# Attention and mixture-of-experts layer on one core: location weights made on eight partitions and spread through DRAM, and a first batch in halves and in another order

## The chip, the cores and the metric

The kernel is written in Bass for one core of a Trainium2 chip. Each engine runs its own instruction list: TensorE (PE) multiplies, VectorE (DVE), ScalarE (ACT) and GpSimd (POOL) work element by element, and SyncE (SP) mostly issues transfers; ACT and POOL issue some too. Engines wait for each other by semaphores, and a waiting instruction holds everything behind it on its engine. The metric is the device time of one execution in microseconds, lower is better.

## The reference, cut to what matters

The input has 8 batches of 1024 tokens of 128 features. A layer norm with per-batch scale and shift (made from the condition `c`) is followed by an attention without a softmax over raw scores: the score of two tokens is multiplied by a location weight, one over their distance (zero on the diagonal), then goes through tanh and exp.

```python
lw = 1.0 / (abs(i - j) + 1e-7) * (i != j)          # 1024 x 1024, same for all batches
h = layernorm(x) * (1 + ca) + sa
weights = exp(tanh(((h @ W + b) @ h.T) * lw)) * (1 - eye)
x = x + ga * (weights / (weights.sum(-1) + 1e-7)) @ h
h = layernorm(x) * (1 + cb) + sb
x = x + gb * (top2_of_8_experts(h) + shared_expert(h))
```

## The kernel before, in words

A token of a batch sits at partition p and group g (8 p + g), so a batch is 128 partitions by G = 8 groups, and the attention of a batch has eight steps t = 0 to 7. The attention phase runs the batches one behind another with work of the batch ahead and the batch behind between the steps; the experts follow. Each engine's order is written out by hand in functions that bear the same names on every engine: `first_batch` for batch 0, `second_batch` for batch 1, `batch` for the middle ones.

In step t of a batch PE makes `scores` (L1742, two halves of 512 columns, three float32r products each: L1731 to L1733), DVE's `weigh` multiplies them by a slice of the location weights `lw` (L1168), ACT's `weights` takes tanh and exp (L838, L840), and PE's `values` multiplies the result by the normalised rows (L1759). A score product may run two steps ahead of DVE (`wait(pe, score_used, G * b + t - 1)`).

Ahead of a batch's scores come: `moments_1` on DVE (eight statistics at L1061, eight aggregations at L1065), `rstd_1` on POOL (an addition and a power, L495), `shift_1` on DVE (L1075), `normalise` on ACT (L816), `transpose_h` on PE (L1714), `transposed` on ACT (tile_y at L826 and h_hi at L829), `split_h` on DVE (h_lo, L1116), `queries` on PE, `queries` on ACT (q_hi, L833) and `split_q` on DVE (q_lo, L1122). h and q are kept as a rounded part (hi) and a rest (lo). For batch 0 this all stands in front of everything, each tensor in two halves; DVE normalises groups 4 to 7 of batch 0 itself (L1098), ACT groups 0 to 3.

`lw` has 15 blocks of 128 columns. POOL writes the distances of the upper eight blocks on all 128 partitions (L498), DVE takes the absolute value, adds 1e-7 and takes the reciprocal in four pieces (L1085), POOL clears the diagonal (`clear_own`), and PE transposes seven blocks in two goes (`mirror`, L1899), which DVE copies into the lower blocks (L1110). `silu_rest` and `columns` make the condition's scale and shift as columns, `modulation` as rows; the latter go through DRAM (`mod_rows`) to all partitions.

`AHEAD` is 6: `rstd_1` and `shift_1` treat batches 3 to 5 in one go in batches 0 and 1, and 6 and 7 in another at the end of batch 1, so `moments_1(6)` and `moments_1(7)` are made in batch 1.

## Time and profile before

| | us |
|---|---|
| median of 3 runs (649.65 to 651.14) | 649.85 |
| the profiled execution | 649.9 |
| its span | 648.2 |
| busy PE, DVE, ACT, POOL | 610.2, 460.7, 397.6, 340.9 |

A timeline row gives start, duration, engine, line, operation, output <- inputs, shape and count; in square brackets how long the engine had stood idle before it, and whose result ended that. A windows row gives a stretch and its length, then the busy time of PE, PEld (PE's weight loads), DVE, ACT and POOL with the number of instructions, then the granted PE clock (1.00 is 2.4 GHz, 0.50 is 1.2 GHz), the busy share of the transfer engines and their GB/s. Times count from the span's start. Starts and durations of consecutive rows overlap a little, since engines are pipelined.

### The profile page before, as it was taken

The page shows a single profiled execution, that of the slowest core. Times are in us where ns is not written, and L with a number is a line of the kernel's source. Part 1 is how long each engine was busy: PE and PEld are TensorE (multiplying, and loading weights), DVE is VectorE, ACT ScalarE, POOL GpSimd, SP SyncE. Part 2 cuts the span into 40 slices and gives each one's busy share as a digit, 9 for nine tenths or more (in the row PEclk, how much of TensorE's full clock was granted, in tenths as well). Part 3 has the DMA queues.
Part 4 walks back from the last instruction along what each step waited for, and adds up shares of the span by engine and source line. Part 5 has one row for each costly group of instructions (what it writes and reads, how often), then busy time and mean ns, then how long its engine had stood idle before and what let it go on. Part 6 is the DMA issues. An engine that isn't in the chain of part 4 may idle for free.

```text
span 648.2 us, 12495 instructions
## 1 busy us (share of the span) xinstructions
PE 610.2 (94%) x4311; PEld 557.4 (86%) x4311; DVE 460.7 (71%) x1415; ACT 397.6 (61%) x635; POOL 340.9 (53%) x341
## 2 busy tenths in 40 slices
PE   3898999999999998986999999999999999999995
PEld 2587988898889897875998999999999999999995
DVE  7889878798989898996775564544545445453788
ACT  3588787878787876554345555565655656555441
POOL 4531614766666666777560575555655556656000
PEclk9899999999999999997999999999999999999998
DMA  7140000111111111111166456656666566601972
GB/s 296 38 163 2 1 1 10 38 33 34 35 34 34 34 39 35 40 47 45 64 197 201 149 175 207 187 178 199 196 204 198 180 196 194 204 31 34 360 305 113
DMA packets 29902, 76.67 MB, mean 118 GB/s; under 512 B 7126, under 2 KB 11374, under 8 KB 29712
## 3 DMA queue, kind: packets, MB, share of 16 engines
q1 hardware_dynamic: 20480, 58.49, 27.2%
q0 software_dynamic: 8640, 16.93, 7.7%
q8 instruction: 34, 0.56, 0.4%
q10 hardware_dynamic: 720, 0.47, 0.2%
q14 instruction: 28, 0.23, 0.1%
HBM read 53.53 MB, written 23.24 MB: 118 GB/s over the span
## 4 chain that ended last, share of the span: by engine, by line
PE 49%; DVE 3%; issue 1%; ACT 1%; ACTq 0%
PE value L1940 18%; PE misc L1940 7%; PE score L1731 7%; PE score L1733 7%; PE score L1732 7%; PE value L1991 2%; PE misc L1772 1%; PE value L2030 1%; DVE res L1644 0%; DVE rows_all L1155 0%; ACT work L967 0%; DVE rows_all L1642 0%; DVE rows_all L1643 0%; DVE rows_all L1640 0%; DVE w_ring L1653 0%
## 5 line engine op out<-in xcount | busy, mean ns | idle before, releaser
L780 POOL DMA_INDIRECT rows_z<-tile_y,tags x138 | 139.2, 1009 | 115.1 <-DVE tile_y L1560 49.5
L1731 PE MATMUL score<-h_hi,h_lo 128*128 128x512 f32 (+1 forms) x252 | 93.8, 372 | 2.2 <-DVE h_hi L1271 1.9
L1759 PE MATMUL value<-w_ring,work 128*128 128x129 f32 x768 | 92.1, 276 | 1.1 <-ACT work L840 1.0
L1759 PEld LDWEIGHTS value<-w_ring,work 128*128 128x128 f32 x768 | 89.6, 192 | 3.2 <-ACT work L840 1.4
L967 ACT ACTIVATE work<-score,w_ring 128x512 f32<-128x512 f32 (+1 forms) x96 | 53.0, 614 | 60.8 <-PE score L1733 59.2
L1733 PE MATMUL score<-h_hi,h_lo 128*128 128x512 f32 (+1 forms) x252 | 88.7, 352 | 0.0
L1732 PE MATMUL score<-h_hi,h_lo 128*128 128x512 f32 (+1 forms) x252 | 88.4, 351 | 0.0
L576 POOL DMA_INDIRECT rows_x<-work,slot x64 | 65.1, 1017 | 39.7 <-issue 15.5
L838 ACT ACTIVATE work<-work 128x1024 f32<-128x1024 f32 x64 | 67.2, 1050 | 26.4 <-DVE work L1168 26.2
L1168 DVE TENSOR_TENSOR work<-score,lw 128x1024 f32<-128x1024 f32 x64 | 76.6, 1214 | 1.9 <-PE score L1733 1.2
L967 ACT ACTIVATE work<-score,w_shared 128x512 f32<-128x512 f32 x64 | 40.3, 684 | 49.9 <-PE score L1733 48.5
L840 ACT ACTIVATE work<-work 128x1024 f32<-128x1024 f32 x64 | 67.8, 1060 | 2.0
L967 ACT ACTIVATE work<-score,rows_all 128x256 f32<-128x256 f32 (+1 forms) x92 | 43.8, 547 | 38.6 <-PE score L1733 37.8
L1731 PE MATMUL score<-q_hi,h_lo 128*128 128x512 f32 x128 | 54.6, 426 | 5.5 <-DVE work L1168 4.9
L1731 PEld LDWEIGHTS score<-h_hi,h_lo 128*128 128x128 f32 x252 | 47.7, 189 | 7.8 <-DVE rows_all L1177 2.0
L1733 PEld LDWEIGHTS score<-h_hi,h_lo 128*128 128x128 f32 x252 | 47.4, 188 | 6.6
L1732 PEld LDWEIGHTS score<-h_hi,h_lo 128*128 128x128 f32 x252 | 47.7, 189 | 4.9
L1733 PE MATMUL score<-q_hi,h_hi 128*128 128x512 f32 x128 | 50.8, 397 | 0.0
L1732 PE MATMUL score<-q_lo,h_hi 128*128 128x512 f32 x128 | 50.6, 396 | 0.0
L1940 PEld LDWEIGHTS value<-w_shared,work 128*128 128x128 f32 x416 | 49.5, 197 | 1.1 <-ACT work L967 0.5
L1940 PE MATMUL value<-w_shared,work 128*128 128x128 f32 x416 | 50.2, 281 | 0.0
L1275 DVE TENSOR_TENSOR h_lo<-w_ring,h_lo 128x512 fp32r<-128x512 f32 x24 | 16.6, 692 | 43.5 <-ACT h_lo L960 43.5
(254 smaller groups left out, 1270.7 us busy)
## 6 DMA issues: line engine op xcount, KB each, us to landing
w_ring<-packs SPq DMA_DIRECT2D x24, 578.0 KB, 3.9
rows_all<-packs SPq DMA_DIRECT2D x23, 578.0 KB, 3.9
lw<-rows_x SPq DMA_DIRECT2D x24, 260.0 KB, 3.8
res<-x SPq DMA_DIRECT2D x8, 512.0 KB, 6.2
h_t<-rows_z SPq DMA_DIRECT2D x3, 1024.0 KB, 10.4
mod<-mod_rows SPq DMA_DIRECT2D x1, 2560.0 KB, 10.0
rows_z<-tile_y,tags POOLq DMA_INDIRECT x142
rows_all<-rows_z SPq DMA_DIRECT2D x2, 1024.0 KB, 12.9
```

The costliest lines, as they stand in the source:

```text
L576: nc.gpsimd.indirect_dma_start(rows_x[:, :], bass.IndirectOffsetOnAxis(ap=slot[b % 2][:, k, g:g + 1], axis=0), (rows_1, rows_2)[k][b % 2][ ...
L780: nc.gpsimd.indirect_dma_start(rows_z[:, :], bass.IndirectOffsetOnAxis(ap=tags[pos][:, k, 0:1].bitcast(I32), axis=0), tile_y[par][:, k, :] ...
L838: nc.scalar.activation(prob[:, t % 4, :], prob[:, t % 4, :], ACT.Tanh).then_inc(tanh_done, 1)
L840: nc.scalar.activation(prob[:, t % 4, :], prob[:, t % 4, :], ACT.Exp).then_inc(exp_done, 1)
L967: ins = nc.scalar.activation(hidden[par][:, c, 0:rows], score[:, c, 0:rows], ACT.Relu, bias=w[:, B1_AT + c:B1_AT + c + 1])
L1168: nc.vector.tensor_tensor(prob[:, t % 4, :].rearrange("p (h n) -> p h n", h=2), score[:, 2 * (t % 2):2 * (t % 2) + 2, :], lw[:, at:at + S] ...
L1275: nc.vector.tensor_tensor(w1_lo[par], w[:, 0:F], w1_hi[par].bitcast(F32), ALU.subtract).then_inc(w_split, 1)
L1731: nc.tensor.matmul(out, a_lo, b_hi, start=True, stop=False)
L1732: nc.tensor.matmul(out, a_hi, b_lo, start=False, stop=False)
L1733: return nc.tensor.matmul(out, a_hi, b_hi, start=False, stop=True)
L1759: ins = nc.tensor.matmul(value[:, s // 3, c0:c0 + D + 1], prob[:, t % 4, s * P:(s + 1) * P], normal[b % 3][:, t, :], start=(t == 0 and s % ...
L1940: ins = nc.tensor.matmul(yacc[par][:, k * D:(k + 1) * D], hidden[part][:, c, k * P:(k + 1) * P], w[:, W2_AT + c * D:W2_AT + (c + 1) * D], ...
```

## The change

The location weight of two tokens depends on their groups and on the difference of their partitions only. The new kernel makes a table `near` of 8 partitions by 256 columns: row r, column m holds one over |8 (127 - m) + r|. SP stores it to DRAM (`lw_rows`) and loads it back in two transfers with a pattern in which partition p reads from column p on, so that every partition gets its own shift. In that layout the column runs against the key's partition, so `weigh` reads each block of 128 columns of `lw` from its end (`[:, :, ::-1]`). `mirror`, `clear_own` and the four reciprocals are gone.

The x of batch 0 is loaded, averaged and normalised in two halves, both on DVE. SP's other loads of x are issued behind the store and the shifted loads. PE multiplies the first scores by halves of the queries (`first_scores`) and makes the modulation rows behind them. `first_batch` has another order on all engines. `AHEAD` is 5.

```diff
-AHEAD = 3 + (B - 2) // 2
+AHEAD = 5
+NEAR = 2 * P
...
# SP
+            load_x(0, 0, G // 2, x_half)
+            load_x(0, G // 2, G, x_in[0])
+            sp.wait_ge(near_ready, 1)
+            sp.dma_start(lw_rows.ap(), near).then_inc(near_stored, 16)
+            sp.wait_ge(wmod_loaded, 16)
+            load_x(1, 0, G, x_in[1])
+            sp.wait_ge(near_stored, 16)
+            for first, n, at in ((G - 1, G, 0), (0, G - 1, NEAR + 1)):
+                shifted = bass.AP(tensor=lw_rows, offset=at, ap=[[1, P], [NEAR, n], [1, P]])
+                sp.dma_start(lw[:, first * P:(first + n) * P].rearrange("p (j q) -> p j q", q=P), shifted).then_inc(lw_loaded, 16)
+            for b in range(2, B):
+                load_x(b, 0, G, x_in[2])
...
# DVE, ahead of batch 0
-            lw_chain(nc.vector.scalar_tensor_tensor(out=lw_from[:, :], in0=lw_from[:, :], scalar=-1.0, in1=lw_from[:, :], op0=ALU.mult, op1=ALU.max))
-            lw_chain(nc.vector.tensor_scalar(lw_from[:, :], lw_from[:, :], EPS_ATT, None, ALU.add))
-            location_weights(0)
-            moments_1(0)
+            lw_chain(nc.vector.scalar_tensor_tensor(out=near, in0=near, scalar=-1.0, in1=near, op0=ALU.mult, op1=ALU.max))
+            lw_chain(nc.vector.tensor_scalar(near, near, EPS_ATT, None, ALU.add))
+            lw_chain(nc.vector.reciprocal(near, near))
+            nc.vector.memset(work[0:1, P - 1:P], 0.0).then_inc(near_ready, 1)
+            first_moments(0)
+            first_moments(1)
             silu_rest()
-            location_weights(1)
-            shift_1(0, 1)
-            normalise_half()
+            first_normalised(0)
             columns()
+            first_normalised(1)
...
# DVE, weigh
-                nc.vector.tensor_tensor(prob[:, t % 4, :].rearrange("p (h n) -> p h n", h=2), score[:, 2 * (t % 2):2 * (t % 2) + 2, :],
-                                        lw[:, at:at + S].rearrange("p (h n) -> p h n", h=2), ALU.mult).then_inc(score_used, 1)
+                nc.vector.tensor_tensor(prob[:, t % 4, :].rearrange("p (g n) -> p g n", g=G),
+                                        score[:, 2 * (t % 2):2 * (t % 2) + 2, :].rearrange("p h (g n) -> p (h g) n", n=P),
+                                        lw[:, at:at + S].rearrange("p (g n) -> p g n", g=G)[:, :, ::-1], ALU.mult).then_inc(score_used, 1)
...
# DVE, first_batch
                 weigh(0, 0)
                 weigh(0, 1)
-                moments_1(2)
+                moments_1(1)
                 weigh(0, 2)
                 weigh(0, 3)
+                shift_1(0, 2)
+                moments_1(2)
+                weigh(0, 4)
                 moments_1(3)
-                weigh(0, 4)
+                weigh(0, 5)
                 split_h(1, 1 - par, 0)
+                split_h(1, 1 - par, 1)
+                weigh(0, 6)
+                split_q(1, 1 - par, 0)
                 moments_1(4)
...
# DVE, second_batch
                 normalise_2(b - 1)
+                moments_1(AHEAD + 1)
                 weigh(b, 5)
-                moments_1(AHEAD + 1)
+                moments_1(AHEAD + 2)
                 weigh(b, 6)
...
# PE
+            def first_scores(par):
+                for half in range(2):
+                    pe.wait_ge(qt_ready, half + 1)
+                    for t in range(2):
+                        keys, at = slice(t * P, (t + 1) * P), slice(half * 512, half * 512 + 512)
+                        ins = product(score[:, 2 * t + half, :], (h_hi[par][:, keys], h_lo[par][:, keys]), (q_hi[par][:, at], q_lo[par][:, at]))
+                        if half:
+                            ins.then_inc(score_ready, 1)
...
             def first_batch(par):
-                pe.wait_ge(mod_evac, 1)
-                scores(0, par, 0)
-                scores(0, par, 1)
+                first_scores(par)
+                modulation()
+                pe.wait_ge(const_ready, 1)
                 scores(0, par, 2)
                 scores(0, par, 3)
-                pe.wait_ge(mirrored, 2)
-                transpose_h(1, 0)
+                pe.wait_ge(mod_evac, 1)
                 values(0, par, 0)
                 scores(0, par, 4)
+                values(0, par, 1)
+                pe.wait_ge(col_ready, 1)
+                transpose_h(1, 0)
```

DVE's list at the very start of the program, before (`lw<-lw` are the location weights, `w_ring` the normalised rows):

```order
L1127 SCALAR_TENSOR_TENSOR lw<-lw 128x1024
L1128 TENSOR_SCALAR lw<-lw 128x1024
L1085 RECIPROCAL lw<-lw 128x256
L1061 BN_STATS stats<-res 128x6 x8
L1065 BN_AGGR moments<-stats 128x2 x8
L1090 TENSOR_SCALAR silu<-silu 128x8
L1091 RECIPROCAL silu<-silu 128x8
L1092 TENSOR_TENSOR silu<-silu,c_sb 128x8
L1085 RECIPROCAL lw<-lw 128x256
L1075 SCALAR_TENSOR_TENSOR shift<-moments,rstd 128x8
L1098 TENSOR_SCALAR w_ring<-res,moments,rstd 128x128 x4
L1103 COPY mod_col<-misc 128x16
```

And in the changed kernel (`work` on 8 partitions is `near`):

```order
L1148 SCALAR_TENSOR_TENSOR work<-work 8x256
L1149 TENSOR_SCALAR work<-work 8x256
L1150 RECIPROCAL work<-work 8x256
L1151 MEMSET work 1x1
L1107 BN_STATS stats<-res 128x6 x4
L1111 BN_AGGR moments<-stats 128x2 x4
L1107 BN_STATS stats<-res 128x6 x4
L1111 BN_AGGR moments<-stats 128x2 x4
L1117 TENSOR_SCALAR silu<-silu 128x8
L1118 RECIPROCAL silu<-silu 128x8
L1119 TENSOR_TENSOR silu<-silu,c_sb 128x8
L1125 TENSOR_SCALAR w_ring<-res,moments,rstd 128x128 x4
```

The work on the location weights stands once in front, and the second and later reciprocals are gone; the statistics come in two groups of four, and the silu chain directly behind them.

ACT's list from the queries of batch 0 on, before (`work<-value 8x768` is the modulation's copy, `w_ring<-res` the normalising of batch 1, `work<-work` a tanh and an exp):

```order
L833 ACTIVATE q_hi<-score,batt_sb 128x512 x2
L808 ACTIVATE work<-value 8x768
L816 ACTIVATE w_ring<-res,shift,rstd 128x128 x8
L838 ACTIVATE work<-work 128x1024
L840 ACTIVATE work<-work 128x1024
L826 ACTIVATE tile_y<-misc,mod_col 128x512
L829 ACTIVATE h_hi<-tile_y 128x512
L838 ACTIVATE work<-work 128x1024
L840 ACTIVATE work<-work 128x1024
L838 ACTIVATE work<-work 128x1024
L840 ACTIVATE work<-work 128x1024
```

And in the changed kernel:

```order
L853 ACTIVATE q_hi<-score,batt_sb 128x512 x2
L858 ACTIVATE work<-work 128x1024
L860 ACTIVATE work<-work 128x1024
L830 ACTIVATE work<-value 8x768
L858 ACTIVATE work<-work 128x1024
L860 ACTIVATE work<-work 128x1024
L858 ACTIVATE work<-work 128x1024
L860 ACTIVATE work<-work 128x1024
L838 ACTIVATE w_ring<-res,shift,rstd 128x128 x8
L858 ACTIVATE work<-work 128x1024
L860 ACTIVATE work<-work 128x1024
```

The first pair of tanh and exp has moved ahead of the modulation's copy, and two more pairs stand ahead of the normalising of batch 1.

DVE's list late in batch 1, before (`work<-score,lw` is a weighing; the row with x2 holds steps 3 and 4):

```order
L1168 TENSOR_TENSOR work<-score,lw 128x1024 x2
L1155 TENSOR_SCALAR rows_all<-res,moments,rstd 128x128 x8
L1168 TENSOR_TENSOR work<-score,lw 128x1024
L1061 BN_STATS stats<-res 128x6 x8
L1065 BN_AGGR moments<-stats 128x2 x8
L1168 TENSOR_TENSOR work<-score,lw 128x1024 x2
L1205 COPY logits<-misc 128x64
```

And in the changed kernel:

```order
L1182 TENSOR_TENSOR work<-score,lw 128x1024 x2
L1172 TENSOR_SCALAR rows_all<-res,moments,rstd 128x128 x8
L1080 BN_STATS stats<-res 128x6 x8
L1084 BN_AGGR moments<-stats 128x2 x8
L1182 TENSOR_TENSOR work<-score,lw 128x1024
L1080 BN_STATS stats<-res 128x6 x8
L1084 BN_AGGR moments<-stats 128x2 x8
L1182 TENSOR_TENSOR work<-score,lw 128x1024 x2
```

A block of statistics and aggregations more stands between the normalising and weigh(1,5).

## Rows read from the trace of the kernel before

**Rows 1.** Busy time of each engine in a middle batch and batch 1 (windows)

```profile
54.00:86.50 32.50, 30.38 (x206) 27.43 (x207) 26.27 (x98) 25.36 (x33) 11.99 (x7) 1.00 0.01 1
119.00:151.00 32.00, 31.51 (x221) 28.27 (x220) 29.11 (x102) 26.00 (x35) 20.90 (x21) 1.00 0.11 36
```

**Rows 2.** PE's timeline at the start

```profile
8.52 1.85 PE L1709 MATMUL misc<-silu,w_ring 128*128 128x8 f32 x8 [8.52 <-DVE silu L1092]
12.08 1.94 PE L1714 MATMUL score<-ident,w_ring 128*128 128x128 f32 x8 [1.72 <-ACT w_ring L816]
...
15.58 0.77 PE L1731 MATMUL score<-h_hi,watt_lo 128*128 128x512 f32 x1 [0.71 <-DVE h_lo L1116]
...
21.20 0.50 PE L1731 MATMUL score<-q_hi,h_lo 128*128 128x512 f32 x1 [0.41 <-ACT work L808]
...
26.29 0.80 PE L1731 MATMUL score<-q_hi,h_lo 128*128 128x512 f32 x1 [2.07 <-DVE work L1168]
```

**Rows 3.** DVE's timeline to the first weighing

```profile
3.95 1.75 DVE L1085 RECIPROCAL lw<-lw 128x256 f32<-128x256 f32 x1
5.62 1.58 DVE L1061 BATCH_NORM_STATS2 stats<-res 128x6 f32<-128x128 f32 x8
7.23 0.65 DVE L1065 BATCH_NORM_AGGREGATE moments<-stats 128x2 f32<-128x6 f32 x8
...
8.21 0.17 DVE L1092 TENSOR_TENSOR silu<-silu,c_sb 128x8 f32<-128x8 f32 x1
...
10.17 1.14 DVE L1098 TENSOR_SCALAR w_ring<-res,moments,rstd 128x128 f32<-128x128 f32 x4
...
18.89 1.39 DVE L1122 SCALAR_TENSOR_TENSOR q_lo<-score,batt_sb,q_hi 128x512 fp32r<-128x512 f32 x2
...
24.72 0.38 DVE L1075 SCALAR_TENSOR_TENSOR shift<-moments,rstd 128x8 f32<-128x8 f32 x1 [2.20 <-POOL rstd L495]
```

**Rows 4.** ACT's timeline from the first transposes to batch 0's end

```profile
13.27 0.78 ACT L826 ACTIVATE tile_y<-score,mod_col 128x512 f32<-128x512 f32 x1 [1.34 <-PE score L1714]
14.08 0.63 ACT L829 ACTIVATE h_hi<-tile_y 128x512 fp32r<-128x512 f32 x1
...
17.24 0.69 ACT L833 ACTIVATE q_hi<-score,batt_sb 128x512 fp32r<-128x512 f32 x1 [1.20 <-PE score L1733]
...
20.35 0.80 ACT L808 ACTIVATE work<-value 8x768 f32<-8x768 f32 x1 [1.14 <-PE value L1904]
25.14 3.19 ACT L816 ACTIVATE w_ring<-res,shift,rstd 128x128 f32<-128x128 f32 x8 [3.98 <-DVE shift L1075]
...
53.60 1.06 ACT L840 ACTIVATE work<-work 128x1024 f32<-128x1024 f32 x1
```

**Rows 5.** Windows, from ACT's first tanh to batch 0's last exponential

```profile
28.23:54.66 26.43, 25.16 (x169) 22.46 (x167) 23.24 (x91) 23.26 (x32) 13.21 (x9) 0.97 0.27 102
```

**Rows 6.** POOL's timeline, the power of batch 0

```profile
8.38 1.68 POOL L495 TENSOR_TENSOR rstd<-rstd,minus_half 128x8 f32<-128x8 f32 x1
```

**Rows 7.** DVE's timeline late in batch 1

```profile
72.58 1.22 DVE L1168 TENSOR_TENSOR work<-score,lw 128x1024 f32<-128x1024 f32 x1
73.72 1.64 DVE L1061 BATCH_NORM_STATS2 stats<-res 128x6 f32<-128x128 f32 x8
```

**Rows 8.** PE's timeline late in batch 1

```profile
74.05 0.48 PE L1731 MATMUL score<-q_hi,h_lo 128*128 128x512 f32 x1
```

**Rows 9.** SP's timeline, the small stores and the next load

```profile
30.23 0.66 SPq L418 DMA_DIRECT2D mod_rows<-work  x2
31.98 0.35 SPq L420 DMA_DIRECT2D mod<-mod_rows  x1
```

**Rows 10.** The page's DMA queues (kind: packets, MB, share of 16 engines)

```profile
q0 software_dynamic: 8640, 16.93, 7.7%
...
q10 hardware_dynamic: 720, 0.47, 0.2%
```

**Rows 11.** Windows, PE's clock behind its wait

```profile
26.30:29.50 3.20, 3.20 (x8) 2.52 (x9) 3.17 (x11) 3.17 (x8) 2.87 (x5) 0.50 0.00 0
```

More of the change, by code:

```diff
@@ L174, in adaln_moe @@
         prob = work[:, 0:4 * S].rearrange("p (t s) -> p t s", t=4)
+        near = work[0:G, 0:NEAR]
         mod_8 = work[0:B, 4 * S:4 * S + MOD].rearrange("p (m d) -> p m d", d=D)
@@ L503, in _ @@
             step(nc.gpsimd.memset(pad_rows[:, :, :], 0.0))
-            step(nc.gpsimd.affine_select(out=ident[:, :], in_=ident[:, :], compare_op=ALU.not_equal, fill=1.0,
-                                         base=0, pattern=[[-1, P]], channel_multiplier=1), wait=False)
+            nc.gpsimd.affine_select(out=ident[:, :], in_=ident[:, :], compare_op=ALU.not_equal, fill=1.0,
+                                    base=0, pattern=[[-1, P]], channel_multiplier=1).then_inc(ident_ready, 1)
             step(nc.gpsimd.affine_select(out=before[:, :], in_=before[:, :], compare_op=ALU.is_gt, fill=0.0,
@@ L512, in _ @@
             pool.wait_ge(const_step, step.now())
-            rstd_1(0, 1)
+            rstd_first(0)
+            rstd_first(1)
             step(nc.gpsimd.memset(carry[:, :], 0.0), wait=False)
@@ L1081, in _, with first_moments @@
             lw_chain = Chain(dve, lw_step, 0)
-            def location_weights(i):
-                at = slice(2 * P * i, 2 * P * i + 2 * P)
-                nc.vector.reciprocal(lw_from[:, at], lw_from[:, at]).then_inc(lw_ready, 1)
+            def first_moments(half):
+                g0, g1 = half * G // 2, half * G // 2 + G // 2
+                dve.wait_ge(*((x_in[0], 16) if half else (x_half, 16)))
+                for g in range(g0, g1):
+                    ins = nc.vector.bn_stats(stats[:, g, :], res[:, g, :])
+                ins.then_inc(ln1_step if half else half_step, 1)
+                dve.wait_ge(*((ln1_step, 1) if half else (half_step, 1)))
+                for g in range(g0, g1):
+                    ins = nc.vector.bn_aggr(moments[:, g, :], stats[:, g, :])
+                ins.then_inc(ln1_moments if half else half_moments, 1)
             def silu_rest():
@@ L1160, in weigh @@
                 if b == 0 and t == 0:
-                    dve.wait_ge(lw_cleared, 1)
-                    dve.wait_ge(lw_ready, 4)
-                if b == 0 and t == 1:
-                    mirror(1)
+                    dve.wait_ge(lw_loaded, 32)
                 dve.wait_ge(score_ready, G * b + t + 1)
@@ L1887, in batch @@
                 gate_logits(b - 1)
-            def mirror(i):
-                if i == 0:
-                    pe.wait_ge(lw_ready, 3)
-                    pe.wait_ge(col_ready, 1)
-                else:
-                    pe.wait_ge(lw_ready, 4)
-                    pe.wait_ge(mirrored, 1)
-                for k in range(G // 2 - i):
-                    t = G // 2 - k if i == 0 else G - 1 - k
-                    ins = nc.tensor.transpose(misc[:, k * P:(k + 1) * P], lw[:, (G - 1 + t) * P:(G + t) * P], ident[:, :])
-                ins.then_inc(mirror_ps_ready, 1)
-            def modulation():
-                for half in range(2):
-                    ins = nc.tensor.matmul(value[0:B, half, 0:MOD // 2], silu[:, :], wmod_sb[:, half * (MOD // 2):(half + 1) * (MOD // 2)], start=True, stop=True)
-                ins.then_inc(mod_ps_ready, 1)
             columns()
-            pe.wait_ge(const_ready, 1)
+            pe.wait_ge(ident_ready, 1)
             transpose_h(0, 0, score[:, 0, :])
             transpose_h(0, 1, score[:, 1, :])
-            mirror(0)
             pe.wait_ge(watt_split, 1)
@@ L1914, in _ @@
             queries(0, 0, 1, score[:, 3, :])
-            modulation()
-            mirror(1)
             batches(pe, batch)
```

86 lines of the change are left out of this document (39 added, 47 removed).

## The prediction

> **What bounds the kernel now.** The chain that ended last is printed only for the time after attention, so for the start I read windows and timelines. In a middle batch (119 to 151) PE works 31.5 of 32.0 us and DVE 29.1, so DVE has 2.9 us to spare; in batch 1 (54 to 86.5) PE works 30.4 of 32.5 and DVE 26.3 [rows 1]. What follows batch 1 is a PE queue almost without gaps, so time won before it should reach the end, and time lost too. The start differs. PE's first scores run at 21.20, DVE's first weighing at 25.02 (behind the shift at 24.72, for which DVE waited 2.20 on POOL), and ACT's first tanh at 28.23, since eight normalising operations of 3.19 us together stand before it [rows 2 to 5]. From there ACT works 23.3 of 26.4 us up to the exponential that ends at 54.66 [rows 4, 5], for which the last value product of batch 0 waits. The change must be judged by when that row comes, and then by batch 1.
>
> **DVE's first microseconds.** A reciprocal over 256 columns costs 1.75 us [rows 3] and there were four. One on 8 partitions has as many columns, so I take the same 1.75, and three go (5.2 us), with the two mirror copies. The absolute value and the addition (1024 columns each before) fall to about a quarter. My estimate: iota done at 1.4, short operations 0.7, reciprocal 1.75, memset 0.1, so near_ready at 4.0. Statistics and aggregations of eight groups cost 1.58 and 0.65 [rows 3]; by halves the same and a wait or two, ending at 6.4. The silu chain starts behind the moments (7.88) and ends at 8.38 before; 0.5 behind 6.4 is 6.9, 1.4 us earlier. That half of x is there at 4.0 and the rest at 5.0 is a guess: the row at 5.62 shows only that all of it was there by then.
>
> **From silu to the first weighing.** PE's column products took 1.85 us [rows 2], so they end at 8.95. The transposes of half 0 follow at once: POOL's power, 1.68 us for 8 columns [rows 6], takes about 1.0 for 4 and is ready at 6.7, and DVE's four normalising operations (1.14 [rows 3]) end at 8.05. DVE then stands before the columns copy until 8.95, and half 1 follows from 9.35 to 10.5. From the first transpose to ACT's tile_y were 1.19 us (12.08 to 13.27), and from there to the end of h_hi 1.44 [rows 2, 4]. So tile_y of half 0 comes at 10.15 instead of 13.27, that of half 1 at 11.8, its h_hi ends at 13.2. With h_lo (0.7), the queries up to q_hi (15.58 to 17.24, 1.66), q_hi itself and q_lo (1.39 for two) [rows 2 to 4] queries start at 12.5 and 14.1, and q_lo ends at 15.6 for half 0 and at 17.05 for half 1. The new order of the scores helps here: those of half 0 need only the first q_lo, and none waits for the modulation's copy (20.35 to 21.15 [rows 4]) any more. They start at 15.75 instead of 21.20. Score matmuls are 0.23 us apart at full clock and 0.43 at half; six at 0.43 and three more at 0.23 to 0.43 put the first complete score at 19.0 to 19.6. No shift stands before the first weighing: **19.2 instead of 25.02**.
>
> **ACT in batch 0.** Its first tanh can start at 20.45. The stretch of 26.4 us to the last exponential held 23.3 of work and 3.1 of waits. Modulation (0.80) and one normalising (3.19) [rows 4] come into it, so 27.3 of work. For the waits I take 2.2: the second queries stand behind split_q of half 0, which now comes after weigh(0,6); the normalising of batch 1 stands behind three exponentials, and its shift is in time (moments at 23.7, power done at 25.9, wanted at 27.4). DVE has four moments blocks between its eight weighings, as before. 20.45 + 27.3 + 2.2 = 49.95, **4.7 us earlier** than 54.66. PE waits for the normalised rows of batch 1 (30.5) about 1.3 us, which doesn't end the batch.
>
> **Batch 1 gives some back.** AHEAD falls from 6 to 5, so this batch computes moments 5, 6 and 7 and not 6 and 7, and one block now comes before weigh(1,5). Before that row (72.58) DVE works without a gap, and PE's next score product starts at 74.05, as soon as weigh(1,5) has ended [rows 7, 8]. A block takes 2.23 us to the next start [rows 7]. So this product waits about 2.2 us, and PE's queue behind it has no gap to take that up. DVE's 6.2 idle us of batch 1 lie behind this place. **Cost 2.2.** POOL's power for batches 3 and 4 (16 columns, was 24) and 5 to 7 (24, was 16) is beside the path.
>
> **Loads.** SP issues the 8 KB store at 4.1. The nearest rows are the two small stores issued from 30.23 to 30.89, which let the next load go at 31.98 [rows 9]: stored by about 5.6, and with x of batch 1 in between, the shifted loads are issued by 6.9. They are 15 x 128 = 1920 pieces of 512 bytes. No row has such a load. Queue 10 moved 720 packets in 0.2% of 16 engines' span (29 ns each, 650 bytes), queue 0 moved 8640 in 7.7% (92 ns) [rows 10]. 120 pieces for each engine take 3.5 to 11 us, behind x of batch 1 (8.2), so lw is there between 11.7 and 19.2. I take 13, as the pieces are nearest to queue 10's. Wanted at 19.2: hidden, at the upper bound just so. x of batches 2 to 7 is pushed back by as much, and moments_1(2) wants it at 26.3.
>
> **Reading backwards.** Each of the 64 weighings now reads lw's blocks of 128 from their end. Forwards it takes 1.22 us [rows 7]; no row has a negative step. Bounds: nothing, or a second cycle for each of 1024 elements, which about doubles it (+1.1). I take nothing, since the two inputs, the output and their types are the same. The Trainium skill (SBUF — State Buffer, section Door 1) says that accesses which stay within a line of 16 bytes go at full rate. By it four elements backwards cost no more than four forwards, and the sum is the same; no run here shows it yet.
>
> **Sum.** 649.9 (the profiled execution: span 648.2 and 1.7 around it; the median of the three runs is 649.85) - 4.7 + 2.2 = **647.4**.
>
> **The rivals.**
> - *Forecast*, net gain 1.95 to 3.4 (646.5 to 647.9): 0.34.
> - *The added moments block is absorbed*, 3.4 to 5.5 us stay, 645.2. For it: DVE idles 6.2 us in batch 1. Against: PE's start at 74.05 right behind weigh(1,5). 0.26.
> - *TensorE's clock falls in the new wait of batch 1.* After PE's wait of 2.07 before 26.29 the granted clock was 0.50, the 1.2 GHz level, from 26.3 to 29.5 [rows 2, 11]; seven matmuls cost 0.2 us more each, 1.4 in all, which gives 648.8. For it: the new wait is as long. Against: before the old one PE had worked only since 21.20, in batch 1 it has worked for longer. 0.14. The Trainium skill (TensorE: Matmul & The Clock Gate, "What's actually happening") has half clock as the default to which idleness returns the array; by that rule the new wait could cost it too, and the trace agrees at 26.3.
> - *The loads are late.* At 92 ns a piece lw lands at 19.2, and each us behind that is lost one for one; x of batches 2 to 7 then comes near 26.3 too. Up to 3 us, 650.4. 0.10.
> - *Reading backwards is slow*, the one on the other side. Doubled, it adds 8.7 us per batch to DVE, of which a middle batch hides 2.9 and batch 1 6.2 [rows 1]: 8.7 + 2.5 + 6 x 5.8 = 46, so about 696. It decides from 2.9 / 8 = 0.36 us a weighing on. 0.09.
> - What I can't name, such as another order fault in batch 0, to 653: 0.07.
>
> **How the numbers follow.** A measurement of this kernel tells about 0.3%, 1.95 us, from no change, and the forecast lies close to that. Faster: the first two, 0.60. Same: clock, loads and a little of the last, 0.26. Slower: 0.14. The range 644.8 to 650.6 reaches from the second rival to late loads and leaves out 696 and the last; the forecast's own is 646.5 to 647.9.
>
> **What would show it.** Right: the first weighing at 19.2 and of 1.22 us, the first tanh at 20.4, the last exponential of batch 0 ending at 50.0, a PE wait of about 2 us before the last score product of batch 1 (near 70) with the clock at 1.00, and from there every row 2.5 us earlier. Wrong: a weighing above 1.5 us, DVE waiting for the lw load or for x behind 26, a batch 1 without the wait, or a last exponential outside 49 to 51.

## The result, and the profile after

The changed kernel takes 649.75 us, the median of 22 runs (648.86 to 650.44), against 651.28 us for the kernel before in 22 runs on the same chips (649.65 to 652.69). The ratio is 0.9977, 95% interval 0.997 to 0.9984: 1.5 us faster (1.0 to 2.0), which is a difference clear of the noise of these runs, but inside the 0.3% below which the prediction called a result "same". The profiled execution has a span of 647.8 us, before 648.2.

The start went better than forecast. PE's timeline of the kernel after, from its start (start us, duration us, engine, line, operation, count, and in brackets the idle time before and who ended it):

```profile
7.70 1.21 PE L1726 MATMUL misc<-silu,w_ring 128*128 128x8 f32 x5
...
12.28 0.76 PE L1748 MATMUL score<-h_hi,watt_lo 128*128 128x512 f32 x1 [0.88 <-DVE h_lo L1137]
...
15.46 0.80 PE L1748 MATMUL score<-q_hi,h_lo 128*128 128x512 f32 x1
16.05 0.51 PE L1749 MATMUL score<-q_lo,h_hi 128*128 128x512 f32 x1
16.40 0.39 PE L1750 MATMUL score<-q_hi,h_hi 128*128 128x512 f32 x1
```

DVE's timeline of the same stretch:

```profile
3.86 0.06 DVE L1151 MEMSET work<- 1x1 f32 x1
...
6.05 0.38 DVE L1111 BATCH_NORM_AGGREGATE moments<-stats 128x2 f32<-128x6 f32 x4
...
18.31 2.35 DVE L1182 TENSOR_TENSOR work<-score,lw 128x1024 f32<-128x1024 f32 x2 [1.50 <-PE score L1750]
```

and ACT's, its first tanh and the last exponential of batch 0:

```profile
19.57 1.06 ACT L858 ACTIVATE work<-work 128x1024 f32<-128x1024 f32 x1 [3.54 <-DVE work L1182]
...
47.61 1.06 ACT L860 ACTIVATE work<-work 128x1024 f32<-128x1024 f32 x1
```

The first scores start at 15.46 instead of 21.20 [rows 2], and batch 0's last exponential ends at 48.67 instead of 54.66: 6.0 us won [rows 4]. What batch 1 did with it shows on DVE:

```profile
45.54 2.29 DVE L1094 SCALAR_TENSOR_TENSOR shift<-moments,rstd 128x16 f32<-128x16 f32 x1 [1.77 <-POOL rstd L514]
47.75 1.63 DVE L1080 BATCH_NORM_STATS2 stats<-res 128x6 f32<-128x128 f32 x8
...
68.36 1.64 DVE L1080 BATCH_NORM_STATS2 stats<-res 128x6 f32<-128x128 f32 x8
70.03 0.65 DVE L1084 BATCH_NORM_AGGREGATE moments<-stats 128x2 f32<-128x6 f32 x8
70.59 1.19 DVE L1182 TENSOR_TENSOR work<-score,lw 128x1024 f32<-128x1024 f32 x1
```

beside this row of POOL, two additions,

```profile
45.40 4.71 POOL L580 TENSOR_TENSOR res<-res,mod 128x1024 f32<-128x1024 f32 x2
```

and on PE, whose two waits of batch 1 these are (the score products of tile 3 and of tile 7):

```profile
56.89 0.51 PE L1748 MATMUL score<-q_hi,h_lo 128*128 128x512 f32 x1 [2.26 <-DVE work L1182]
...
71.83 0.50 PE L1748 MATMUL score<-q_hi,h_lo 128*128 128x512 f32 x1 [1.08 <-DVE work L1182]
```

Windows of the kernel after (bounds, length, busy us of PE, PE's loads, DVE, ACT, POOL, then the granted clock, DMA share, GB/s):

```profile
52.00:60.00 8.00, 5.74 (x22) 4.45 (x21) 7.90 (x18) 6.24 (x9) 0.00 (x0) 0.83 0.00 1
60.00:76.00 16.00, 14.92 (x101) 13.50 (x101) 14.84 (x63) 10.26 (x12) 8.20 (x6) 0.98 0.01 2
270.00:290.00 20.00, 17.11 (x109) 15.80 (x109) 16.90 (x69) 10.57 (x16) 13.91 (x13) 0.83 0.13 42
```

Before, the clock was 1.00 in the last of these windows (rows of before stand with the repeated profiles below) and no row of batch 1 was slow. After, it is at its lower level, 0.50 or 1.2 GHz, from 57 to 60 us and in parts of 275 to 285.

To follow a lead through a trace I took the same rows of ACT in each (its tanh and exponential rows, and the exponential of the routing gap) and subtracted their starts from those in the first profile of before. Each column is a place in time of that profile. The last column is the median less the median of before, in runs taken beside it. The other columns are of one execution each, and not always of a typical one: that of e2 was the slowest of its five runs (649.72 us). One run of e5 (695.53 us, at a mean granted clock of 0.85 where its others have 0.98 to 0.99) is left out of its median.

| kernel | 28.23 | 53.60 | 63.09 | 66.79 | 84.00 | 103.79 | 280.84 | 308.95 | span | median, difference to before |
|---|---|---|---|---|---|---|---|---|---|---|
| changed | -8.66 | -5.99 | -5.13 | -3.55 | -2.21 | -2.20 | -2.00 | -0.80 | -0.4 | -1.5 |
| changed, again | -8.51 | -5.84 | -4.99 | -3.38 | -2.03 | -2.02 | -1.85 | -1.85 | -0.6 | |
| before, again | +0.01 | +0.05 | +0.04 | +0.03 | +0.03 | +0.04 | +0.19 | +1.92 | +2.8 | |
| e1 moments and last shift moved | -8.90 | -6.22 | -5.37 | -3.78 | -3.78 | -2.54 | -2.13 | -0.89 | -0.6 | -1.4 |
| e2 first shift moved | -8.13 | -5.44 | -5.43 | -5.44 | -1.76 | -1.78 | -1.59 | -1.59 | -0.2 | -2.6 |
| e3 both | -8.48 | -5.81 | -5.81 | -5.82 | -5.83 | -4.59 | -4.04 | -2.90 | -2.9 | -3.8 |
| e5 both, power split | -8.70 | -6.01 | -6.00 | -6.01 | -6.01 | -5.90 | -5.29 | -4.05 | -3.6 | -5.1 |
| e7 the same, end filled | -9.12 | -6.44 | -6.43 | -6.45 | -6.46 | -6.35 | -6.28 | -6.94 | -5.4 | -6.9 |
| e6 changed, waits filled | -7.79 | -5.12 | -4.24 | -4.10 | -2.21 | -2.23 | -1.78 | -1.04 | -1.1 | -2.6 |
| e11 changed, end filled | -8.11 | -5.46 | -4.58 | -2.96 | -1.61 | -1.63 | -1.15 | -1.85 | -1.7 | -3.0 |
| e4 weights alone | -1.36 | -1.98 | -1.98 | -1.99 | -2.00 | -1.99 | -1.86 | -0.70 | -0.5 | -1.8 |
| e8 weights loaded last | -5.28 | -2.40 | -1.54 | -1.55 | +0.48 | +0.50 | +0.76 | +2.01 | +2.4 | +1.4 |

The reader is to see where a row loses its lead. The changed kernel loses 0.86 us between 53.60 and 63.09, 1.58 to 66.79, 1.34 to 84.00, nothing worth the name for 190 us, then 1.2 us in the last 30 us of the attention. The rest goes at one place right behind the row of the column 308.95. These are the first 32 products of the shared expert that PE makes behind the last logits, in before, before again, changed, and changed again:

```profile
306.54 5.22 PE L1940 MATMUL value<-w_shared,work 128*128 128x128 f32 x32
```

```profile
308.46 6.15 PE L1940 MATMUL value<-w_shared,work 128*128 128x128 f32 x32
```

```profile
305.74 5.77 PE L1952 MATMUL value<-w_shared,work 128*128 128x128 f32 x32
```

```profile
304.68 6.45 PE L1952 MATMUL value<-w_shared,work 128*128 128x128 f32 x32
```

The last three rows are 0.9, 0.55 and 1.2 us longer than the first, that of the profile with which all are compared, and ACT's next row (at 317.21 there) comes 2.84 us later, 0.25 earlier and 0.63 earlier: against the column 308.95 just these 0.9, 0.55 and 1.2 us are lost. From that row to the end of the span no lead of these three changes by more than 0.1 us.

### The profile page after: what moved, and what is told of

Same layout as the page of the kernel before. It is cut to its first block, busy times and chain, and to the rows that moved or that the text cites. A ratio compares the mean times of both kernels' runs of the same rounds, so it can differ in the third digit from the quotient of the medians.

```text
span 647.8 us, 12480 instructions
## 1 busy us (share of the span) xinstructions
PE 612.4 (95%) x4304; PEld 559.4 (86%) x4304; DVE 454.9 (70%) x1414; ACT 396.2 (61%) x631; POOL 339.2 (52%) x342
## 4 chain that ended last, share of the span: by engine, by line
PE 49%; DVE 3%; issue 1%; ACT 1%; ACTq 0%
PE value L1952 18%; PE misc L1952 7%; PE score L1748 7%; PE score L1750 7%; PE score L1749 7%; PE value L2003 2%; PE misc L1789 1%; PE value L2042 1%; DVE res L1661 0%; DVE rows_all L1172 0%; ACT work L986 0%; DVE rows_all L1660 0%; DVE rows_all L1659 0%; DVE rows_all L1657 0%; DVE h_t L1670 0%
## 5 line engine op out<-in xcount | busy, mean ns | idle before, releaser
L1776 PE MATMUL value<-w_ring,work 128*128 128x129 f32 x768 | 94.1, 280 | 1.0 <-ACT work L860 0.9
L1776 PEld LDWEIGHTS value<-w_ring,work 128*128 128x128 f32 x768 | 92.1, 196 | 3.3 <-ACT work L860 1.3
L1182 DVE TENSOR_TENSOR work<-score,lw 128x1024 f32<-128x1024 f32 x64 | 76.4, 1214 | 3.7 <-PE score L1750 3.2
```

Source lines behind the costliest of these rows:

```text
L1182: nc.vector.tensor_tensor(prob[:, t % 4, :].rearrange("p (g n) -> p g n", g=G), score[:, 2 * (t % 2):2 * (t % 2) + 2, :].rearrange("p h (g ...
L1776: ins = nc.tensor.matmul(value[:, s // 3, c0:c0 + D + 1], prob[:, t % 4, s * P:(s + 1) * P], normal[b % 3][:, t, :], start=(t == 0 and s % ...
```

## The experiments

**e1, the two pieces late in batch 1 moved.**

```diff
@@ DVE, second_batch @@
                 normalise_2(b - 1)
-                moments_1(AHEAD + 1)
                 weigh(b, 5)
-                moments_1(AHEAD + 2)
+                moments_1(AHEAD + 1)
                 weigh(b, 6)
                 weigh(b, 7)
+                moments_1(AHEAD + 2)
                 route_chain[b - 1] = choose(b - 1)
-                shift_1(AHEAD, B)
@@ DVE, batch, behind scale_attended(b - 1) @@
+                if b == 2:
+                    shift_1(AHEAD, B)
```

> The changed kernel, with batch 1's two added pieces of work placed elsewhere: the moments of batch 6 stand behind the weighing of tile 5 and those of batch 7 behind that of tile 7 (as the kernel before had its one block), and the shift rows of batches 5 to 7 are made in batch 2 behind the attended scores. Nothing is left out. Theory 1 (the order of VectorE's work in batch 1 costs two waits of TensorE): the wait before the last score product of batch 1 (1.08 us in the changed kernel, whose PE row is at 71.83) is gone, and batch 2 and all after it start 1.0 to 1.6 us earlier than in the changed kernel; median 648.3 to 649.0. Rival, theory 2 (the changed kernel's gain is lost to falls of TensorE's granted clock in batch 1 and at the end of the attention, whatever the order in batch 1): the same start, and a time within 0.4 us of the changed kernel's, because the earlier start is paid back where the clock falls. Rival, theory 3 (what is lost is lost to the loads or to reading backwards): within 0.3 us of the changed kernel everywhere.

649.67 us (ratio to before 0.9978, 0.9969 to 0.9987): above the 648.3 to 649.0 of theory 1, it is the changed kernel's. The table shows why both theories are half right. The wait of 1.08 us is gone and the lead at 84.00 is 3.78 instead of 2.21, as theory 1 has it. Then 1.2 us go between 84.00 and 103.79, at a place that neither theory named. DVE in e1:

```profile
81.97 0.22 DVE L1237 TENSOR_TENSOR hot<-expert_no,top_f 128x64 f32<-128x64 f32 x1
82.22 2.27 DVE L1239 TENSOR_TENSOR prefix<-hot 128x64 f32<-128x64 f32 x1
```

beside this row of its POOL:

```profile
82.02 2.40 POOL L580 TENSOR_TENSOR res<-res,mod 128x1024 f32<-128x1024 f32 x1
```

The addition over 64 columns took 2.27 us and ended when POOL's addition ended; in the changed kernel the same line takes 0.23. POOL's power over three batches now came later and pushed POOL's addition for batch 2 onto it.

**e2, the first shift moved.**

```diff
@@ DVE, second_batch @@
-                shift_1(3, AHEAD)
                 moments_1(AHEAD)
                 weigh(b, 0)
+                shift_1(3, AHEAD)
```

> The changed kernel with one call moved: in batch 1 the shift rows of batches 3 and 4 are made behind the moments of batch 5 and the weighing of tile 0, not ahead of both. Nothing is left out. Theory 1 (VectorE stands at these shift rows for GpSimd's power and additions, 1.77 us idle at 43.8 and a multiplication of 2.29 us at 45.54, and the tile behind it comes late): TensorE's wait before the score product of tile 3 of batch 1 falls from 2.26 to about 1.4 us, the chain behind it comes 0.8 to 1.0 us earlier, and the fall of the granted clock at 57 to 60 us, which follows that wait, is gone and gives back about 1.6 us more: batch 2 starts 2.4 us earlier, median 647.4 to 648.2. If the clock falls all the same, 0.8 us at most: about 649. Rival (the stall moves to the weighing of tile 1 or to the attended rows of batch 0 instead of going away): within 0.3 us of the changed kernel.

648.44 us (0.9951, 0.9936 to 0.9966), 1.1 to 1.3 us below the changed kernel, a little less than expected. PE in e2:

```profile
56.59 0.50 PE L1748 MATMUL score<-q_hi,h_lo 128*128 128x512 f32 x1 [1.41 <-DVE work L1182]
...
70.63 0.50 PE L1748 MATMUL score<-q_hi,h_lo 128*128 128x512 f32 x1 [1.77 <-DVE work L1182]
```

The first wait is 1.41 us, the clock stays at 1.00 behind it, and the lead holds at 5.44 up to 66.79. (The moved shift rows still take 1.44 us at 49.25, beside an addition of POOL, but the weighing of tile 0 now stands ahead of them.) Then the second wait, 1.08 us in the changed kernel, is 1.77, and now the clock falls behind that one (window 72 to 76 of e2: 0.57):

```profile
72.00:76.00 4.00, 4.00 (x22) 3.96 (x21) 2.05 (x11) 1.72 (x2) 2.88 (x2) 0.57 0.00 0
```

So 3.7 us go between 66.79 and 84.00. Of the two waits of batch 1, moving one away made the other worse. The five runs of e2 spread over 2.6 us (647.15 to 649.72) and this profile is of the slowest, so whether the clock falls there in the others too is not shown.

**e3, both moves.**

> Both moves of the two kernels before this in the changed kernel; nothing is left out. Theory 1: the gains add up, 3.4 to 3.8 us at the start of batch 2, so that most of the 6.0 us that the first batch gained stand there; what of it the end of the attention and the expert part keep is open, since the changed kernel lost 1.7 us there: median 646.0 to 647.5, and faster than both kernels. Theory 2 (later falls of the clock take the gain back): the start of batch 2 is 3.4 us earlier or more, the time within 1 us of the changed kernel's. Rival: the moved shift rows and moments meet the same GpSimd and stall batch 2 instead, 649.5 or more.

647.30 us (0.9941, 0.9924 to 0.9958), as expected. The lead at 84.00 is 5.83: nothing of the 5.8 us of the first batch is lost in batch 1. The 1.2 us of e1's collision go again behind it. Theory 1 holds for batch 1; as theory 2 has it, a fall of the clock at the end of the attention (0.91 in the window 270 to 290) goes with another 1.1 us lost from 280.84 to 308.95. The 0.5 us that go slowly between 103.79 and 280.84 I can't name.

**e4, the location weights alone**, in the kernel before: no halves, no new orders, AHEAD = 6, the shifted loads between x of batch 1 and x of batch 2.

> The kernel before with the location weights alone made as in the changed kernel (on eight partitions, stored to DRAM, loaded shifted, read backwards; no mirror products or copies, no clearing, no reciprocals on 1024 columns), while x of batch 0 comes whole, the constants are waited for as before, the orders in all batches are the kernel before's, and AHEAD is 6. Nothing is left out. Theory 1 (the removed work on VectorE and the mirror products are most of the gain in batch 0, and the order of batch 1 is what lost it): the first exponential of batch 0 ends 3 to 4 us earlier than before, the last one 2.5 to 4 us earlier, no new wait in batch 1, and a time at or below the changed kernel's: 647.5 to 649.5. Theory 2 (falls of the clock swallow whatever the start gains): the start as said, and a median within 0.5 us of the changed kernel's or slower. Rival (the first loads and the order are what gains, the weights alone nothing): the first scores are no earlier, within 0.5 us of before, 650.5 to 651.5.

649.31 us (0.9975, 0.9961 to 0.9989), as expected, and as good as the whole change. But the lead at 53.60 is 1.98 us of 5.99, less than the 2.5 expected at the least, and the first tanh is only 1.36 earlier, where I had expected 3 to 4 for the first exponential. What held batch 0 there is DVE's wait for the shift of batch 1 ahead of its first weighing:

```profile
23.34 0.39 DVE L1075 SCALAR_TENSOR_TENSOR shift<-moments,rstd 128x8 f32<-128x8 f32 x1 [2.21 <-POOL rstd L503]
```

By difference, four of the 6.0 us come from the halves and the order. Their profit and batch 1's new losses (3.8 us) cancel, which is why the small part alone reaches the same median.

**e5, POOL's power split**, so that its addition for batch 2 lies elsewhere (on top of e3).

```diff
@@ POOL, second_batch @@
-                rstd_1(AHEAD, B)
+                rstd_1(AHEAD, AHEAD + 2)
@@ POOL, batch @@
                 add_shift(b)
+                if b == 2:
+                    rstd_1(AHEAD + 2, B)
```

> The kernel with both moves, and GpSimd's power for batches 5 to 7 split: that of batches 5 and 6 stays behind the shifted rows of batch 0, that of batch 7 comes behind the addition of batch 2 in place of ahead of it. Nothing is left out. In the kernel with both moves that addition started at 79.97 us, behind a power over three batches of 4.19 us, and VectorE's addition of two SBUF operands beside it took 2.27 us at 80.18, where it takes 0.23 us in the kernel before: 1.1 us of the chain was lost in batch 2. Theory (GpSimd's addition holds VectorE's operations whose operands are all in SBUF): the addition lies at about 75 to 77.5 us beside the maxima and the idle time, the long operation is gone, and batch 3 starts 1.0 to 1.2 us earlier than with both moves, 5.6 to 5.9 us earlier than before; median 645.8 to 646.8. Rival (the loss in batch 2 is the order of TensorE or ScalarE, not that collision): within 0.3 us of the kernel with both moves, 647.0 to 647.6.

646.28 us (0.9921, 0.9898 to 0.9943), as expected. POOL and DVE in e5:

```profile
74.71 2.35 POOL L580 TENSOR_TENSOR res<-res,mod 128x1024 f32<-128x1024 f32 x1
```

```profile
80.00 0.22 DVE L1241 TENSOR_TENSOR prefix<-hot 128x64 f32<-128x64 f32 x1
```

POOL's addition now ends while DVE is idle, the 2.27 us are 0.22 again, and the lead at 103.79 is 5.90. The collision is shown, and the rival is out.

**e6, products of no use in the two waits** of the changed kernel.

```diff
+            def filler(par, n):
+                for _ in range(n):
+                    nc.tensor.matmul(value[:, 2, 388:512], h_hi[par][:, 0:P], q_hi[par][:, 0:124],
+                                     start=False, stop=False, skip_group_check=True)
@@ PE, second_batch @@
+                pe.wait_ge(value_used, b)
+                filler(par, 24)
                 scores(b, par, 3)
...
+                filler(par, 12)
                 scores(b, par, 7)
```

> The changed kernel with products of no use in TensorE's two waits of batch 1: 24 of 124 columns ahead of the score product of tile 3, 12 ahead of that of tile 7, into columns of a PSUM bank that nobody reads. Nothing is left out; 36 products are added, in time in which TensorE had nothing to do. Theory 2 (behind the wait of 2.26 us the granted clock fell at 57 to 60 us, and that cost 1.6 us of its own): with the wait filled the clock stays at 1.00 there, the second query product of batch 2 comes 1.4 to 1.8 us earlier than in the changed kernel, and the median is 0.8 to 1.6 us lower, 648.2 to 649.0. Theory 1 alone (the waits are the whole loss, and the clock costs next to nothing): the same waits in time, the start of batch 2 and the median within 0.4 us of the changed kernel's. Rival (the added products delay the score products): 0.5 us slower or more.

648.81 us (0.9968, 0.9952 to 0.9983); the two windows of e6 in batch 1:

```profile
52.00:60.00 8.00, 8.00 (x52) 7.13 (x52) 7.90 (x19) 7.00 (x9) 0.00 (x0) 1.00 0.00 1
60.00:76.00 16.00, 15.66 (x112) 14.35 (x111) 15.62 (x64) 10.26 (x12) 8.21 (x6) 1.00 0.01 2
```

The clock stayed up, 0.83 before. This execution began 0.9 us later than the changed kernel's (see the last section), and that is still so at 63.09 (4.24 against 5.13); at 66.79 it leads by 0.55. So the fall had cost 1.45 us, as theory 2 said. But at 84.00 both have 2.21: where PE is on time, the added moments block costs 1.9 us and not 1.3. (e8 has no fall of the clock in batch 1 either, and no added products, and loses 2.0 us there.) The clock's cost is real and partly covers the block's. The median is 0.9 us below the changed kernel's, in the range expected, but the two intervals overlap, and four of the twelve runs of e6 (650.41 to 651.37) are about as slow as the slowest of the changed kernel or slower. This one execution, with its late start, shows no lead over it at 84.00. So the 1.45 us in this stretch are shown, and what they are worth in the whole time is not.

**e7 and e11, products of no use at the end of the attention**, in e5 and in the changed kernel.

```diff
@@ PE, last_batch: filler_2(n) is n products of ident by before into value's spare columns @@
+                filler_2(2)
                 pe.wait_ge(rank_used, b - 1)
                 transpose_h2(b - 1, 0)
                 values(b, par, 5)
                 transpose_h2(b - 1, 1)
+                filler_2(3)
                 gate_logits(b - 1)
@@ PE, ahead of shared_up(0) @@
             pe.wait_ge(value_used, B)
+            filler_2(4)
@@ PE, ahead of the last batch's transposes @@
             pe.wait_ge(rank_used, B - 1)
+            for _ in range(12):
+                nc.tensor.matmul(misc[:, 0:P], before[:, :], ident[:, :], start=True, stop=True)
```

> The kernel with both moves and the split power, and products of no use in TensorE's waits at the end of the attention: 5 small ones ahead of the last batches' transposes and logits, 4 ahead of the first product of the shared expert, 12 ahead of the transposes of the last batch, where TensorE waited 3.4 to 4.3 us in all kernels so far and the granted clock was at 0.50 to about 309 us. Nothing is left out. Theory (what the start gains is lost again at the end of the attention because the granted clock falls there): the clock stays near 1.00 from 270 to 312 us, the logits' products of the last batch (3.58 us for 16 of them) take 2 us, and the time is 1.5 to 3.5 us below that of the kernel without the fill, 642.5 to 645.0. Rival (that stretch waits for VectorE's route and the transfers, not for TensorE): the clock stays up and the time is within 0.5 us of the kernel without the fill.

> The changed kernel with the products of no use at the end of the attention alone (5 small ones ahead of the last transposes and logits, 4 ahead of the shared expert's first product, 12 ahead of the transposes of the last batch); batch 1 is as changed. Nothing is left out. Theory (the fill's 1.8 us, measured with the moved and split kernel, is a gain of its own, whatever batch 1 does, since all kernels wait there): 1.4 to 2.2 us below the changed kernel, 647.5 to 648.4. Rival (it gains only where the start is early enough): within 0.5 us of the changed kernel, 649.3 to 650.2.

e7: 644.55 us (0.9886, 0.9863 to 0.991), 1.7 us below e5, the fastest here. e11: 648.27 (0.9955, 0.9939 to 0.9972), about 1.5 us below the changed kernel. What is left idle ahead of the last transposes is 1.46 us in both, where e5 had 3.4 and e3 4.3. But the clock did not stay near 1.00: e7 has 0.91 in 270 to 290 and 0.78 in 300 to 312 (e5 0.83 and 0.73), and the last logits' products took 2.49 us in e7 and 3.59 in e11, for 3.58 in e5 and in the changed kernel. The gain came as expected, by less of a rise in the clock than I had thought. The table has its place: between 280.84 and 308.95 both filled kernels win 0.7 us against the first profile of before, where e5 and the changed kernel lose 1.2. The window 300 to 312 of e7:

```profile
300.00:312.00 12.00, 12.00 (x77) 11.66 (x77) 8.51 (x53) 1.19 (x3) 7.31 (x8) 0.78 0.13 45
```

**e8, the weights' loads last in SP's queue.**

> The changed kernel with the two shifted loads of the location weights issued behind the loads of x of batches 2 to 7 instead of ahead of them. Nothing is left out. The rival of the forecast that puts the loss on late loads: where the weights come behind 3.1 MB of x they land at 18 to 22 us, the first weighing (at 18.31 us in the changed kernel) waits for them, and batch 0 is up to 3 us later; the same time as the changed kernel would mean that their place in the queue is worth nothing, and that the changed kernel, where they come 3.1 MB earlier, has no wait for them at all. Expected: first weighing 18.3 to 21, median 649.5 to 652.

652.83 us (1.0018, 1.0005 to 1.0031), 0.8 us above what I had expected. Now DVE waits for them:

```profile
21.69 2.36 DVE L1182 TENSOR_TENSOR work<-score,lw 128x1024 f32<-128x1024 f32 x2 [5.00 <-DMA lw<-lw_rows]
```

This is 3.4 us later than in the changed kernel (I had expected 18.3 to 21), and the median is 3.1 us later. Where the change puts the loads they are hidden: both were issued from 6.33 to 7.34 and took 4.7 and 6.6 us to land, so by 13.9 us at the latest, and DVE wanted them at 18.31.

**e9 and e10, both kernels once more.**

> The changed kernel once more, unchanged, for a second profile of it. Theory 1 (the waits of batch 1 stand in the order of the work): the same waits of 2.26 and 1.08 us, or of 2.26 and 1.77 us where the clock keeps its level behind the first. Theory 2 (the granted clock does not rise and fall at the same places in every execution): the rise in the first score products, at 15.3 to 18.05 us in the profiles so far, and the falls at 57 and 275 us need not come at the same instants again, and the chain behind is up to 1.8 us earlier or later. Rival (everything comes again to 0.1 us): then the clock follows from the order of the work alone.

> The kernel before once more, unchanged, for a second profile of it: its runs lie between 649.65 and 652.9 us with a median near 651.3, and the profile from which the forecast was made was one of the fastest, 649.9. Theory 2: in a slower execution of it the granted clock falls somewhere where it did not in that profile, at the end of the attention first of all, and the difference of 1 to 2 us stands there. Rival: the waits or the transfers are longer and the clock is the same.

649.26 and 652.74 us. The waits of the changed kernel came again (2.24 and 1.05 us), and so did the fall behind the first. The fall near 275 did not. In the kernel before a fall came there that the first profile does not have. The window 270 to 290, of before:

```profile
270.00:290.00 20.00, 16.26 (x122) 14.62 (x121) 18.31 (x73) 11.21 (x16) 14.84 (x14) 1.00 0.15 48
```

of before again:

```profile
270.00:290.00 20.00, 16.76 (x90) 15.29 (x89) 15.96 (x62) 9.43 (x13) 13.04 (x13) 0.74 0.15 48
```

and of the changed kernel again:

```profile
270.00:290.00 20.00, 16.80 (x120) 14.99 (x119) 18.31 (x72) 10.95 (x17) 14.84 (x14) 1.00 0.14 45
```

The two profiles of before agree within 0.2 us up to 280.84 and end 2.8 us apart: 1.7 us arise up to 308.95 and 0.9 in the 32 products behind it. That is nearly the spread of its runs (3.0 us). The changed kernel's repetition kept 1.85 us to 308.95 and ended only 0.6 ahead: its clock was at 0.50 behind the wait of 4.25 us ahead of the last transposes, and stood at 0.57 over 300 to 312, for 0.61 before, and the 32 products took 6.45 us and not 5.22. So even without a fall near 275 a lead of 1.9 us is cut to 0.6.

## Why the prediction was wrong, point by point

- **The first microseconds** held: near_ready forecast at 4.0, measured 3.92; moments 6.4 and 6.43; column products ended at 8.91 for 8.95, the queries started at 12.28 and 13.70 for 12.5 and 14.1, the first score at 15.46 for 15.75.
- **Batch 0** was undersized: 6.0 us won for 4.7. The first weighing came at 18.31 and not 19.2, because the score products started 0.3 us earlier and ran slowly for two and not for six; the stretch from tanh to the last exponential took 29.1 us for 29.5, with 26.9 of work for 27.3 and the 2.2 of waits that I had taken.
- **Batch 1** gave back 3.8 us, forecast 2.2. The block of moments ahead of the weighing of tile 5 was the right mechanism and nearly the right size (1.3 us here, 1.9 in e6 where PE is on time). Of DVE's 6.2 idle us, which I had put behind this place, only 5.0 lie there (8.87 of 13.92 us busy from 72.58 on), which changes nothing here. Not forecast were two others. The shift rows of batches 3 and 4, which I had put "beside the path" with POOL's power, stood ahead of the first weighing of batch 1: DVE waited 1.77 us for the power and then took 2.29 us for a multiplication over 16 columns because POOL's addition had begun 0.14 us before it. That cost 0.86 (e2, where it is moved: 0.01); how much of it is the wait for the power and how much the addition, no run separates. And behind the wait that this lengthened to 2.26 us, the clock fell: 1.6 us (1.45 by e6). The clock rival was right in kind, 1.4 us, but I gave it to the other wait, where the changed kernel did not show it and e2 did. The trace of before could have warned me that POOL's additions are not beside the path. Its shift rows late in batch 0 had met them too: over 8 and 24 columns they took 1.24 and 1.28 us, where one over 16 columns at 85.33 took 0.17. DVE, then POOL, before:

```profile
48.15 1.24 DVE L1075 SCALAR_TENSOR_TENSOR shift<-moments,rstd 128x8 f32<-128x8 f32 x1
49.32 1.21 DVE L1168 TENSOR_TENSOR work<-score,lw 128x1024 f32<-128x1024 f32 x1
50.45 1.28 DVE L1075 SCALAR_TENSOR_TENSOR shift<-moments,rstd 128x24 f32<-128x24 f32 x1
```

```profile
46.99 4.70 POOL L550 TENSOR_TENSOR res<-res,mod 128x1024 f32<-128x1024 f32 x2
```

- **"From there every row 2.5 us earlier"** is the step that failed, with the premise under it, that time won ahead of PE's queue almost without gaps should reach the end. At 103.79 the lead was 2.2, so the forecast looked right up to there, but by luck: two wrong sizes of opposite sign (1.3 us more won in batch 0, 1.6 more lost in batch 1) had almost cancelled. Then it fell to 0.8 at 308.95 and to 0.25 behind the 32 products in the profiled execution, and from 1.85 to 0.63 in the repetition. Leads do not pass through the end of the attention unchanged: PE waits there for DVE (1.95 us before 282.93 in before, 4.3 us before 300.29), the clock falls or doesn't, and the position of the fall moves the rest. In medians the loss is smaller, 2.2 to 1.5.
- **The base** was the second half of the miss. I took 649.9 from a profile that has no fall at 275 to 285, and three runs near it; over 22 runs the kernel before is at 651.28. Against that, the forecast's difference of 2.5 us would have been 648.8, and the measured one is 1.5.
- **Reading backwards** costs nothing that can be seen. The weighings of both kernels, before and after, have 64 rows with a mean of 1214 ns in both (76.6 and 76.4 us together):

```profile
L1182 DVE TENSOR_TENSOR work<-score,lw 128x1024 f32<-128x1024 f32 x64 | 76.4, 1214 | 3.7 <-PE score L1750 3.2
```

  The Trainium skill (SBUF — State Buffer, "Door 1: The DMA port swizzle (why `[64,N]` ≈ `[32,N]`)") says that consecutive accesses to one line of 16 bytes get the full rate. It does not speak of going backwards; that its rule covers this was the prediction's reading, and the trace agrees for blocks of 128 with step -1.
- **The loads** were hidden, landing near the 13 us that I took.
- The measured 649.75 lies in the range of 644.8 to 650.6, but in the case "same", which held 0.26. It lies in the range only because that reached up to late loads, which did not come: the base 1.4 us too low and the difference 1.0 us too large both put the forecast too low.

What stays open: why the clock falls at the end of the attention in some executions of the same program and not in others. The runs show that it does and what it costs, not what decides it.

## What to carry over

A lead that batch 0 wins is only worth what the next hand-written stretch doesn't spend: here one shift call, one block of moments and a fall of the clock behind a wait took 3.8 of 6.0 us, and putting four calls and one power elsewhere kept nearly all of it to 103 us (-5.1 us in the median, -6.9 with the end filled). Look for what each engine's operation runs beside, not only for what it waits for: an operation of 0.2 us that meets another engine's 2.4 us at the wrong instant takes 2 us more, of which the chain lost 1.2 in e1 and e3. And take the base of a small forecast from several profiles, since one execution of this kernel says nothing better than 3 us.

## What the runs showed of the hardware

- DVE's operations on two tensors in SBUF are held while POOL adds two tensors there: 2.28 to 2.29 us for 0.17 (changed kernel twice, e1, e6, e8, e11) and 2.27 for 0.23 (e1, e3), ending within 0.1 us of POOL's row each time, and free again when POOL's row was moved (e5). Weighings, which read one tensor from PSUM, took 1.22 beside POOL's additions, and small two-tensor operations took 0.15 and 0.22, as elsewhere, beside the last 0.6 us of POOL's power of 4.19 us (e1, e3). The Trainium skill (SBUF — State Buffer, "SBUF: two separate sides") has the port pair that DVE and POOL share as an exclusive lock for the whole instruction; for POOL's addition the rows agree, for its power they don't.
- In batch 1 the granted clock fell behind PE waits of 2.24 to 2.28 us (four profiles) and of 1.77 (e2), and stayed at 1.00 behind waits of 1.36 to 1.42. But it stayed there too behind 2.25 and 1.78 us in e8, and at the end of the attention it fell or stayed for the same waits in two executions of one program. It is not the length of one wait that decides.
- How long the first score products ran at the lower level differed as well. The start of ACT's first tanh lay between 19.11 and 20.44 us in the nine profiles (changed kernel twice, e1, e2, e3, e5, e6, e7, e11) whose programs are the same up to there, with q_lo at the same place to 0.15 us; in e6 they became fast at 18.4, in e7 at once:

```profile
17.62 0.63 PE L1750 MATMUL score<-q_hi,h_hi 128*128 128x512 f32 x1
18.05 0.52 PE L1748 MATMUL score<-q_hi,h_lo 128*128 128x512 f32 x1
18.41 0.40 PE L1749 MATMUL score<-q_lo,h_hi 128*128 128x512 f32 x1
```

  That is a spread of 1.3 us at the start of one and the same program. The Trainium skill (TensorE: Matmul & The Clock Gate, "What's actually happening") says that the number of slow products at a start differs between runs of one kernel; these rows agree.
